# Result rows of two mixtures of experts added into the stream by accumulating transfers

## The edit

The result rows are numbered partition by partition: token `128 t + p` now has row `64 p + t` in its half of `pairs_dram`, so 8 tiles of one partition are 4 KB in one piece. `combine` no longer has buffers or adds on an engine: GpSimd issues 16 transfers of 512 KB that add what they fetch into `x_sb`, 8 for the first half and then 8 for the second, each of the latter behind the landing of the one before it on the same tiles. VectorE takes the statistics, or SyncE stores the output, for 8 tiles at a time, once both have landed.

```diff
-        self.nc.gpsimd.iota(self.ids[:], pattern=[[P, T], [TOK, 2]], base=0, channel_multiplier=1)...
-        self.nc.gpsimd.iota(self.stride[:], pattern=[[0, T], [0, 2]], base=T * P, channel_multiplier=0)...
+        self.nc.gpsimd.iota(self.ids[:], pattern=[[1, T], [TOK, 2]], base=0, channel_multiplier=NT)...
+        self.nc.gpsimd.iota(self.stride[:], pattern=[[0, T], [0, 2]], base=T, channel_multiplier=0)...
...
-    kept = out_dram.rearrange("(k t p) d -> p k t d", k=2, p=P)
+    CHUNK = 8
+    N = NT // CHUNK
+    kept = out_dram.rearrange("(k p t) d -> k p t d", k=2, p=P)
+
+    @block.gpsimd
+    def _(pool):
+        for k in range(2):
+            for g in range(N):
+                tiles = slice(CHUNK * g, CHUNK * g + CHUNK)
+                if k:
+                    pool.wait_ge(added[g], 16)
+                pool.dma_start(x_sb[:, tiles, :], kept[k, :, tiles, :], accum_op=ALU.add).then_inc(added[g], 16)
+
+    @block.vector
+    def _(vec):
+        if out is None:
+            for g in range(N):
+                vec.wait_ge(added[g], 32)
+                for t in range(CHUNK * g, CHUNK * g + CHUNK):
+                    last = nc.vector.bn_stats(stats[:, t, :], x_sb[:, t, :])
+                last.then_inc(stats_written, 1)
+            vec.wait_ge(stats_written, N)
 
     @block.sync
     def _(sp):
-        for g in range(NM):
-            if g >= RING:
-                sp.wait_ge(summed, g - RING + 1)
-            for k in range(2):
-                sp.dma_start(pairs[g % RING][:, k, :, :], kept[:, k, TT * g:TT * (g + 1), :]).then_inc(...)
-
-    @block.gpsimd
-    def _(pool):
-        for g in range(NM):
-            pool.wait_ge(pairs_in[g % RING], 32 * (g // RING + 1))
-            if g >= 2:
-                pool.wait_ge(stream_ready, g - 1)
-            nc.gpsimd.tensor_tensor(sums[g % 2][:], pairs[g % RING][:, 0, :, :], pairs[g % RING][:, 1, :, :], ALU.add)...
-
-    @block.vector
-    def _(vec):
-        for g in range(NM):
-            vec.wait_ge(summed, g + 1)
-            tiles = x_sb[:, TT * g:TT * (g + 1), :]
-            nc.vector.tensor_tensor(tiles, sums[g % 2][:], tiles, ALU.add).then_inc(stream_ready, 1)
...
-    @block.scalar
-    def _(act):
         if out is not None:
             view = out.rearrange("(t two) s d -> (two s) t d", two=2)
-            for g in range(NM):
-                act.wait_ge(stream_ready, g + 1)
-                act.dma_start(view[:, TT * g:TT * (g + 1), :], x_sb[:, TT * g:TT * (g + 1), :]).then_inc(stored, 16)
-            act.wait_ge(stored, 16 * NM)
+            for g in range(N):
+                tiles = slice(CHUNK * g, CHUNK * g + CHUNK)
+                sp.wait_ge(added[g], 32)
+                sp.dma_start(view[:, tiles, :], x_sb[:, tiles, :]).then_inc(stored, 16)
+            sp.wait_ge(stored, 16 * N)
```

More of the change, by code:

```diff
@@ L388, in begin_on_pool @@
         self.nc.gpsimd.memset(self.three_halves[:], 1.5).then_inc(self.const_done, 1)
-        self.nc.gpsimd.iota(self.ids[:], pattern=[[P, T], [TOK, 2]], base=0, channel_multiplier=1).then_inc(self.const_done, 1)
-        self.nc.gpsimd.iota(self.stride[:], pattern=[[0, T], [0, 2]], base=T * P, channel_multiplier=0).then_inc(self.const_done, 1)
+        self.nc.gpsimd.iota(self.ids[:], pattern=[[1, T], [TOK, 2]], base=0, channel_multiplier=NT).then_inc(self.const_done, 1)
+        self.nc.gpsimd.iota(self.stride[:], pattern=[[0, T], [0, 2]], base=T, channel_multiplier=0).then_inc(self.const_done, 1)
         self.nc.gpsimd.iota(self.zero_ids[:], pattern=[[0, T], [0, 2]], base=0, channel_multiplier=0).then_inc(self.const_done, 1)
@@ L1491, in combine @@
 def combine(nc, stack, new_sem, tag, out_dram, x_sb, stats, out):
[L1497 to L1501, removed]
@@ L1502, in combine @@
-    block = stack.enter_context(nc.Block())
-    kept = out_dram.rearrange("(k t p) d -> p k t d", k=2, p=P)
+    CHUNK = 8
+    N = NT // CHUNK
+    added = [new_sem(f"{tag}c_added{g}") for g in range(N)]
+    stored, stats_written = new_sem(f"{tag}c_stored"), new_sem(f"{tag}c_stats_written")
+    block = stack.enter_context(nc.Block())
+    kept = out_dram.rearrange("(k p t) d -> k p t d", k=2, p=P)
[7 more added lines that the diff above has]
+                pool.dma_start(x_sb[:, tiles, :], kept[k, :, tiles, :], accum_op=ALU.add).then_inc(added[g], 16)
@@ L1505, in _ @@
+    @block.vector
[7 more added lines that the diff above has]
+            vec.wait_ge(stats_written, N)
     @block.sync
     def _(sp):
-        for g in range(NM):
-            if g >= RING:
-                sp.wait_ge(summed, g - RING + 1)
-            for k in range(2):
-                sp.dma_start(pairs[g % RING][:, k, :, :], kept[:, k, TT * g:TT * (g + 1), :]).then_inc(pairs_in[g % RING], 16)
@@ L1513, in _ @@
-    @block.gpsimd
-    def _(pool):
-        for g in range(NM):
-            pool.wait_ge(pairs_in[g % RING], 32 * (g // RING + 1))
-            if g >= 2:
-                pool.wait_ge(stream_ready, g - 1)
-            nc.gpsimd.tensor_tensor(sums[g % 2][:], pairs[g % RING][:, 0, :, :], pairs[g % RING][:, 1, :, :],
-                                    ALU.add).then_inc(summed, 1)
-    @block.vector
-    def _(vec):
-        for g in range(NM):
-            vec.wait_ge(summed, g + 1)
-            tiles = x_sb[:, TT * g:TT * (g + 1), :]
-            nc.vector.tensor_tensor(tiles, sums[g % 2][:], tiles, ALU.add).then_inc(stream_ready, 1)
[L1528 to L1534, removed]
```

## The computation

```python
x = x + jnp.tanh(g_xattn[0]) * _L0_xattn_ref(ctx_1024, _layernorm(x), ...)
x = x + jnp.tanh(g_ffn[0])   * _L0_ffn_ref(_layernorm(x), ...)
x = x + jnp.tanh(g_xattn[1]) * _L1_xattn_ref(_layernorm(x), ctx_1024, ctx_1024, ...)
x = x + jnp.tanh(g_ffn[1])   * _L1_ffn_ref(_layernorm(x), ...)
...
def _L0_ffn_ref(x, ...):          # _L1_ffn_ref is alike, with silu(h1) * h3
    _, top_idx = jax.lax.top_k(gate_probs, 2)
    ...
    return jnp.einsum('bsef,bse->bsf', expert_out, selected)
```

## Where the time went without the edit

| | us |
|---|---|
| median of 3 runs (2261.79 to 2268.81) | 2264.64 |
| the profiled execution's own time | 2249.29 |
| its span in the trace | 2247.5 |
| PE busy in it | 1878.7 (84%) |
| VectorE busy | 1485.7 (66%) |
| ScalarE busy | 1505.0 (67%) |
| GpSimd busy | 1147.7 (51%) |

### One profiled run, no edit

The page is one execution under the profiler, slowest core; times in us unless marked ns, Lnnn a source line. Parts: engine busy times, 40 slices in busy tenths (PEclk is TensorE's granted clock), DMA queues, the critical chain, the costliest instruction groups (busy, mean ns, idle before and its releaser), DMA issues. The chain is left out here.

```text
span 2247.5 us, 47283 instructions
## 1 busy us (share of the span) xinstructions
PE 1878.7 (84%) x13815; PEld 1706.6 (76%) x13815; DVE 1485.7 (66%) x3722; ACT 1505.0 (67%) x4511; POOL 1147.7 (51%) x1401
## 2 busy tenths in 40 slices
PE   2699999999999999994399992399999998459990
PEld 2599999999999999994299992277777776359980
DVE  3677778787878878774355554267877787536662
ACT  1488888888888888882277771277666665346760
POOL 2233335545454636365356566233455665548884
PEclk9699999999999999997699996699999999579995
DMA  9999910000000000000377765400000000158867
GB/s 188 167 164 163 166 28 12 10 10 14 8 16 6 16 4 19 2 21 19 125 219 220 219 212 150 129 1 1 11 19 19 19 19 19 38 158 245 236 192 227
DMA packets 197805, 197.19 MB, mean 88 GB/s; under 512 B 17902, under 2 KB 168837, under 8 KB 197456
## 3 DMA queue, kind: packets, MB, share of 16 engines
q1 hardware_dynamic: 163120, 152.23, 28.9%
q0 software_dynamic: 17696, 33.89, 4.7%
q10 hardware_dynamic: 16768, 8.39, 1.7%
HBM read 119.20 MB, written 81.29 MB: 89 GB/s over the span
## 5 line engine op out<-in xcount | busy, mean ns | idle before, releaser
L1067 POOL TENSOR_TENSOR a_probs<-a_exps,a_rsums 128x512 f32<-128x512 f32 x256 | 266.1, 1039 | 399.7 <-DVE a_rsums L965 384.8
L938 ACT ACTIVATE a_exps<-a_p_scores,a_negmax 128x128 f32<-128x128 f32 x1024 | 363.9, 377 | 0.9 <-DVE a_negmax L969 0.9
L437 POOL DMA_INDIRECT rows_dram<-a_r_payload,a_r_slots x256 | 257.2, 1005 | 118.8 <-DVE a_r_payload L282 62.2
L823 PE MATMUL a_p_scores<-a_kvT,a_queries 128*128 128x128 f32 x2048 | 270.3, 275 | 0.0
L823 PEld LDWEIGHTS a_p_scores<-a_kvT,a_queries 128*128 128x128 f32 x2048 | 251.1, 191 | 0.0
L974 DVE TENSOR_TENSOR a_probsT_lo<-a_p_probsT,a_probsT_hi 128x512 fp32r<-128x512 f32 x256 | 176.9, 691 | 75.6 <-ACT a_probsT_hi L923 73.9
L1902 POOL TENSOR_TENSOR a_key_heads<-a_keys,a_head_mask 128x512 f32<-128x512 f32 x128 | 133.0, 1040 | 175.2 <-PE a_p_scores L1706 162.4
L938 ACT ACTIVATION_READ_ACCUMULATOR a_exps<-a_p_scores,a_negmax 128x1 f32 x1024 | 220.3, 215 | 0.0
L969 DVE TENSOR_REDUCE a_negmax<-a_p_scores 128x4 f32<-128x512 f32 x256 | 174.4, 681 | 52.9 <-PE a_p_scores L823 46.9
L923 ACT CAST a_probsT_hi<-a_p_probsT 128x512 fp32r<-128x512 f32 x256 | 151.1, 590 | 80.2 <-PE a_p_probsT L832 79.2
L981 DVE TENSOR_TENSOR a_attended_lo<-a_p_attended,a_attended_hi 128x512 fp32r<-128x512 f32 x256 | 176.9, 691 | 4.2 <-ACT a_attended_hi L930 1.7
(11 more groups left out here) (286 smaller groups left out, 5796.5 us busy)
## 6 DMA issues: line engine op xcount, KB each, us to landing
m0x_weights<-m_weights_dram SPq DMA_DIRECT2D x71, 514.5 KB, 3.5
rows_dram<-a_blank SPq DMA_DIRECT2D x64, 520.0 KB, 11.6
m1x_weights<-m_weights_dram SPq DMA_DIRECT2D x71, 384.0 KB, 3.6
m0x_rows<-rows_dram SPq DMA_DIRECT2D x71, 130.0 KB
m1x_rows<-rows_dram SPq DMA_DIRECT2D x71, 130.0 KB
m0c_pairs<-pairs_dram SPq DMA_DIRECT2D x32, 256.0 KB, 4.5
m1c_pairs<-pairs_dram SPq DMA_DIRECT2D x32, 256.0 KB, 6.2
ctx_sb<-in_ctx_dram ACTq DMA_DIRECT2D x8, 512.0 KB
```

The source lines that it names most:

```text
L437: pool.indirect_dma_start(out=self.rows_dram, out_offset=bass.IndirectOffsetOnAxis(ap=self.slots(h)[:, t, k:k + 1], axis=0), in_=self.payl ...
L823: last = nc.tensor.matmul(p_scores[u % 2][:, i, :], queries[:, 4 * half + i, b, :, :], kvT[j][:, b, :, :], start=True, stop=True)
L938: last = nc.scalar.activation(exps[u % 2][:, i, :], p_scores[u % 2][:, i, :], ACT.Exp, bias=negmax[u % 2][:, i:i + 1], accum_out=sums[u % ...
L1067: nc.gpsimd.tensor_tensor(probs[us % 2][:], exps[us % 2][:], rsums[us % 2][:].unsqueeze(2).broadcast_to([P, 4, P]), ALU.mult).then_inc(pro ...
```

## Forecast, written ahead of the run

Transfer engines were taken to bound both mixtures' last stages: 8 and 11 us more for adding transfers, plus 3 us for late stores, minus 2 us for dropped adds, sum 20 us, giving 2284 us, range 2250 to 2325 us.

## Measured

Run time went up by 0.84%.

The kernel takes 2284.11 us (median of 5 runs, 2278.95 to 2286.92) against 2264.64 us of before (5 runs). The ratio is 1.0084, with a 95% interval from 1.0063 to 1.0106: about 19.5 us slower.

The account below looks back on a forecast made before the run.

Parts of the forecast that it names:

- the price of an adding transfer: Both mixtures' last stages: every transfer also reads its destination, making them 37 and 47 us, 8 and 11 us longer.
- The rate of adding: Both last stages: 4 KB pieces move faster than the best 345 GB/s shown, by an estimated factor of 1.3.
- The adds run in the shadow of the transfers: Both last stages: VectorE and GpSimd adds hide behind the transfers, so removing them gains only 2 us.
- The output: Second mixture's last stage: 21 MB moved with the 4.2 MB output, 47 us instead of 36, plus 3 us.
- late start: Second mixture: nothing stored until the second round of adds begins to land, and a last 512 KB store; 3 us added.
- The numbering and the scatters: Result scatters, rows now 32 KB apart: slowing by some per cent would cost a few us, held by the range.
- The other side: Both last stages: destination read overlaps wholly, 345 GB/s or more, kernel about 2256 us; chance of over 0.3% faster 0.28.

## Afterwards

### Why the prediction was right, and where it was not

The direction, the cause and the size held: 2284 us were foreseen, 2284.11 us were measured. That the two agree this closely is luck. Three terms of the sum were off, and their errors cancelled in both stages.

**The main cause is the price of an adding transfer.** Measured by themselves, in a kernel with such transfers put ahead of the second stage, 4.19 MB in 4 KB pieces move at about 390 GB/s when copied on GpSimd's queue, and at about 210 GB/s when added from the same source on the same queue. A plain fetch in the 512 B pieces of before runs at about 290 GB/s. The change replaced the plain 290 by the adding 210 in the two stages that fetch and add the result rows. In the second the transfer engines are full nearly from start to end. By their records their work there grew from 42.7 to 57.5 us, and the stage by 14.1 us; the first grew by 7.1 us. With 512 B pieces kept and only the adding taken over, the kernel took 2297.58 us against 2260.0 us.

The Trainium skill's page "DMA: Bandwidth & Descriptors", section "Rules for kernel authors", says that an accumulating transfer reads its destination and writes it later. The factor of 1.9 here agrees with a second read of the same size, though no run here shows the read apart from the add itself.

**The rate of adding.** The forecast had source and destination read at 448 GB/s together. Twice the measured 210 is 420 GB/s, so the term was somewhat too hopeful. In the first stage the transfers were forecast to become 8 us longer. From the first packet to the last they became 10.9 us longer, 30.5 to 41.4 us (31.5 to 43.3 us by the engines' records).

**"The adds run in the shadow of the transfers" was the step that failed.** It nearly holds in the second stage, and not in the first. In the first VectorE, before the change, adds and also takes the statistics, is busy for 29.6 of the 32.8 us from its first add to its last statistics, and ends about 6 us after the last row has landed. With the numbering alone changed, the fetch of this stage shrank from 31.5 to 25.6 us of transfers and the stage only from 39.2 to 38.2 us. The forecast took off 2 us for the adds of both stages. By taking them away the change gained back 4.4 us in the first stage alone: the next stage's first load starts 3.2 us after the last packet, and started 7.6 us after it before. So 10.9 us more for the transfers, with 0.6 us more from their first issue to their first packet, became 7.1 us, by chance near the 8 foreseen.

**The output.** The store of the output was forecast at the 448 GB/s of larger pieces, with 3 us on top for its late start. But its pieces remain 512 B, and it runs at up to 347 GB/s as before; 4.19 MB then take some 12 us. The late start is no cost of its own: the engines are full until shortly before the end, so the sum of their work sets it. The forecast for the stage, 11 us for the transfers and 3 for the start, came near the 14.1 us, by other terms.

**The numbering and the scatters.** Slower scatters were held possible in the new numbering. The traces give no sign of that: with the numbering alone ScalarE waited 44.8 us for them, against 44.3 before, and with the old numbering and adding transfers it waited 50.0 us. After the change it waited 52.2 us in one kernel and 46.3 us in another with the same work up to there, and what moves these waits stays open. The numbering is in fact the good half of the change. Alone it took the kernel from 2260.0 to 2253.42 us, ratio 0.9974 with an interval from 0.9951 to 0.9996; adding transfers in the old numbering took it to 2297.58 us, a loss of 37.6 us where the whole change lost 19.5.

**The other side.** Held possible was that the read of the destination overlaps wholly with that of the source, so that adding is as fast as copying. It is refuted by 390 against 210 GB/s.

### What to carry to other kernels

Where the transfer engines are the limit, do not hand them an add that VectorE and GpSimd can do beside them. Whether an adding transfer pays where an engine's add is what ends the stage and the transfer engines have room was not tried here. A change of layout that makes pieces longer is worth trying by itself: here it gained 6.6 us alone, and 19.5 us were lost with the adding on top. Before a stage is called bound by transfers, look at what is still busy after the last landing.

### What the runs showed of the hardware that was not expected

Two queues shared the transfer engines packet by packet here, not byte by byte. While 4 KB pieces were added on q0 and the output went out on q1 in 512 B pieces, from 2254 to 2271 us after the change, the output got 0.33 of 3.61 MB. Queue, kind, packets, MB and share of the 16 engines:

```profile
q0 software_dynamic: 896, 3.28, 96.9%
q1 hardware_dynamic: 650, 0.33, 9.4%
```

The output's first packet moved at 2258.1 us; from 2258 to 2271 us the two queues moved 600 pieces of 4 KB and 650 of 512 B. In the changed kernel with the old numbering both have 512 B pieces, and from 2258 to 2278 us of that run they move the same number of packets:

```profile
q0 software_dynamic: 3999, 2.02, 79.0%
q1 hardware_dynamic: 4001, 2.02, 50.7%
```

The Trainium skill's page "DMA: Bandwidth & Descriptors", section "Queues, rings and completion order", says that an engine takes turns between its queues a whole packet at a time. These counts agree with that. The queue of short pieces got little beside the one of long pieces: 0.33 of the 2.79 MB that moved from 2258 to 2271 us.

Longer pieces also made a plain fetch faster than expected, 290 to 410 GB/s on the same queue from 512 B to 4 KB, while an add gained only from 180 to 210.

An add on VectorE that began while one of GpSimd ran took longer. In the second stage before the change each began once GpSimd's had ended, and VectorE's 16 adds took 0.69 us each. In the later half of the first they took about 1.13 us (start, duration, engine and line):

```profile
1395.87 1.26 POOL L1519 TENSOR_TENSOR m0c_sums<-m0c_pairs 128x512 f32<-128x512 f32 x1 [0.69 <-DVE x_sb L1527]
1396.55 1.12 DVE L1527 TENSOR_TENSOR x_sb<-m0c_sums,x_sb 128x512 f32<-128x512 f32 x1
```

That is part of why VectorE had so little room in the first stage.
